# A fused eight-layer hybrid block on eight cores: one gelu chunk of the ternary feed-forward squared on ScalarE, the mean square summed from three terms in one PSUM bank

## The chip, the cores and the metric

The kernel runs on all 8 cores of one Trainium2 chip. Each core works on one sequence of 256 tokens with 128 features, and no core talks to another. The metric is the device time in microseconds of the slowest core; lower is better.

## What is computed

Eight layers with residuals, each behind a layer norm: causal attention (A), the ternary feed-forward (F), an attention with 16 heads and a context matrix (B), the same feed-forward again (f), linear plus windowed attention (C), a mixture of experts (D), six layers of linear attention with a small feed-forward (E), the mixture again (d). The change lies in the feed-forward:

```python
def _ternary_linear(x, w):
    alpha = jnp.mean(jnp.abs(w))
    w_t = jnp.sign(w) * (jnp.abs(w) > 0.5 * alpha)
    rms = jnp.sqrt(jnp.sum(x * x, axis=-1, keepdims=True)) / jnp.sqrt(d)
    return jnp.einsum('bsd,fd->bsf', x / (rms + 1e-8), w_t)
h = gelu(_ternary_linear(x, w_up))        # 128 -> 512 features
x = x + _ternary_linear(h, w_down)        # 512 -> 128 features
```

The second `rms` is taken over the 512 gelu outputs of a token. That sum of squares is what the change computes in another way.

## The kernel before

Every engine has its own hand-written program (the blocks of `hybrid_program`), and they meet by semaphores that only count up. A `wait_ge` holds its engine and all that is queued behind it there. The order of the phases is A, F, B, f, C, D, six times E, d. A `link` makes VectorE wait for its own last result.

The tokens are two tiles of 128 (T = 2), the 512 hidden features four chunks of 128 (NF = 4). In a feed-forward (`ffn(n, key)` in each engine's program, n = 0 for F, 1 for f) the work runs so:

- TensorE transposes the normalised x (`ln_transpose`, with dummies ahead of it), multiplies by the ternary upper weights into four banks (`f_h`), and then, chunk by chunk, by the lower weights (`wdnT`) into two banks `y`, one for each token tile. Behind the third chunk's y matmuls it adds up the squares over the features: a matmul with the squares `f_sq` as weights and a column of `ones`, one output column for each token tile. It does so for both pairs of chunks there, and then the last chunk's y matmuls.
- ScalarE takes gelu of each chunk out of PSUM into `f_hT` (L1527), and then loads the table for Exp ahead of the next phase (`load_table`, L1520).
- VectorE squares each chunk and adds two and two (L957, all its tensor_tensor operations are recorded there); then it scales the sums out of PSUM (L1116), waits for GpSimd to take the square root (L1808), adds 1e-8, inverts (L1119, L1120) and adds the scaled y to x (L1123). In F it makes the ternary lower weights just ahead of the squares, in f it prepares weights of phase E there.

In the trace `f_hT` and `f_sq` are parts of the buffer called turns, and all eight PSUM banks are ps. Matmuls of `mm` are L351, transposes L364. An f32 matmul is two records, of a weight load (PEld) and a matmul (PE) each.

PSUM has eight banks. `claim` hands them out in a ring (`ring["banks"]`): the next user of a bank waits on TensorE for the semaphore that says that the last user's result has been read (`freed_by`). Some claims name their banks: in `prepare_d`, which stands between f and C, `gate_c` is put in the last bank, with `moe_up` ahead of it and `up_c` behind it from the ring; in C the scores take turns in banks 0 to 2 (`score_banks`), the outputs in 3 and 4, and after the first spreads the ring is banks 5 to 7. `spread_out(i)` of C makes the keys and queries of four heads in PSUM; ScalarE copies the queries out (L1588, semaphore `c_spread`), and `window_scores(i)` multiplies them by the keys.

`keep_busy(o, n)` issues n matmuls of `ident` by `ident` whose result nobody reads (the dummies).

Of the kernel before, what the change touches and what calls it, by code (L numbers as in the profile page):

```python
# [14 lines left out]
ALU = mybir.AluOpType  # L15
ACT = mybir.ActivationFunctionType
# [5 lines left out]
T = SEQ // P  # L22
# [8 lines left out]
FF = 512  # L31
NF = FF // P
# [32 lines left out]
def x_sum_after(key, tile):  # L65

    return T * PHASES.index(key) + tile + 1
# [38 lines left out]
def hybrid_program(nc, w, out):  # L106
    with ExitStack() as ctx:
        def sb(name, shape, dt=F32):
            return ctx.enter_context(nc.sbuf_tensor(name, shape, dt))
# [21 lines left out]
        ones = sb("ones", [P, P])  # L131
# [83 lines left out]
        f_hT, f_sq = take(NF, SEQ), take(NF, SEQ)  # L215
        f_r = sb("f_r", [P, 4, T])
# [60 lines left out]
        def S(name):  # L277
            if name not in sems:
                sems[name] = ctx.enter_context(nc.semaphore(name))
            return sems[name]  # L280
# [8 lines left out]
        def claim(pe, name, sem, value, among=None):  # L289
            banks = among or ring["banks"]  # L290
            taken[banks] = taken.get(banks, -1) + 1
            b = banks[taken[banks] % len(banks)]
            if b in freed_by:
                pe.wait_ge(*freed_by[b])
            freed_by[b] = (S(sem), value)
            where[name] = b
            return ps[:, b, :]

        def bank(name):
            return ps[:, where[name], :]  # L300
# [5 lines left out]
        def tile_cols(t):  # L306
            return slice(t * P, (t + 1) * P)
# [41 lines left out]
        def _(pe):  # L349
            def mm(o, lhsT, rhs, start=True, stop=True):  # L350
                return pe.matmul(o, lhsT, rhs, start=start, stop=stop, skip_group_check=True)  # L351
# [6 lines left out]
            def ln_transpose(u, busy=7):  # L358
                for t in range(T):
                    o = claim(pe, ("ln", u, t), f"ln_xT{t}", u + 1)  # L360
                    if t == 0:
                        keep_busy(o, busy)
                    pe.wait_ge(S("ln_xn"), xn_count(u) + t + 1)
                    pe.transpose(o[:, 0:P], xn[:, t, :], ident[:, :]).then_inc(S("ln_T"), 1)  # L364
# [4 lines left out]
            def up(u, outs, lhsT, done):  # L369

                order = [(0, 0), (1, 0), (0, 1), (1, 1)] + [(c, t) for c in range(2, NF) for t in range(T)]
                for c, t in order:
                    if c == 0:
                        wait_xnT(u, t)
                    last = mm(outs(c, t)[:, tile_cols(t)], lhsT(c), xnT[:, tile_cols(t)])
                    if t == T - 1:
                        last.then_inc(S(done), 1)
# [73 lines left out]
            def ffn(n, key):  # L451
                u = LN_OF[key]
                ln_transpose(u, (13, 14)[n])
                pe.wait_ge(S("f_w"), 1)
                hidden = [claim(pe, ("f_h", n, c), "f_gelu", n * NF + c + 1) for c in range(NF)]
                up(u, lambda c, t: hidden[c], lambda c: wupT[:, tile_cols(c)], "f_h_mm")
                y = [claim(pe, ("f_y", n, t), "x_sum", x_sum_after(key, t)) for t in range(T)]
                ss = [claim(pe, ("f_ss", n, t), "f_ms", n + 1) for t in range(T)]

                def squares(pair):  # L460
                    pe.wait_ge(S("f_sq"), n * NF // 2 + pair + 1)
                    for t in range(T):
                        last = mm(ss[t][:, 0:1], f_sq[:, pair, tile_cols(t)], ones[:, 0:1], pair == 0, pair == NF // 2 - 1)
                    last.then_inc(S("f_ss_mm"), 1)

                pe.wait_ge(S("f_w"), 2)
                for c in range(NF):
                    pe.wait_ge(S("f_gelu"), n * NF + c + 1)
                    for t in range(T):
                        last = mm(y[t][:, 0:P], f_hT[:, c, tile_cols(t)], wdnT[:, c, :], c == 0, c == NF - 1)  # L470
                        if c == NF - 1:
                            last.then_inc(S("f_y_mm"), 1)
                    if c == NF // 2:
                        squares(0)
                    if c == NF - 2:
                        squares(1)

            def phase_b():
                u = LN_OF["B"]
# [461 lines left out]
        def _(dve):  # L941
            own = [0]

            def link(ins):

                own[0] += 1
                ins.then_inc(S("dve_own"), 1)
                dve.wait_ge(S("dve_own"), own[0])
# [7 lines left out]
            def tt(o, a, b, op):  # L956
                return dve.tensor_tensor(o, a, b, op)  # L957

            def ln_stats(u, src, arrived):

                first = own[0]
                own[0] += 2 * T
                for t in range(T):
                    arrived(t)
                    dve.bn_stats(st[:, t, :], src[:, t, :]).then_inc(S("dve_own"), 1)
                for t in range(T):
                    dve.wait_ge(S("dve_own"), first + t + 1)
                    dve.bn_aggr(mv[:, t, :], st[:, t, :]).then_inc(S("dve_own"), 1)
                dve.wait_ge(S("dve_own"), own[0])
                if u in TWIN:  # L970

                    eps2 = TWIN[u][0]
                    dve.tensor_scalar(var_eps[:, 1, :], mv[:, :, 1], 1.0 + eps2, eps2 * LN_EPS, ALU.mult, ALU.add)
                elif u in (LN_OF["F"], LN_OF["f"]):
                    dve.tensor_copy(var_eps[:, 1, :], mv[:, :, 1])
                dve.tensor_scalar(var_eps[:, 0, :], mv[:, :, 1], LN_EPS, None, ALU.add).then_inc(S("ln_var"), 1)  # L976
# [110 lines left out]
            def ffn(n, key):  # L1087
                u = LN_OF[key]
                ln_stats(u, x, x_ready(key))
                if n == 0:  # L1090

                    ternary(0)
                else:
                    prepare_d()

                dve.wait_ge(S("f_roots"), n + 1)
                link(dve.scalar_tensor_tensor(out=root[:, 2, :], in0=root[:, 0, :], scalar=1e-8, in1=root[:, 1, :],
                                              op0=ALU.mult, op1=ALU.add))
                link(dve.reciprocal(root[:, 3, :], root[:, 2, :]))
                ln_apply(u, x, root[:, 3, :])  # L1100
                ln_turned(u)
                if n == 0:
                    ternary(1)
                else:
                    center_outputs(0)
                for pair in range(NF // 2):
                    for i in range(2):
                        c = 2 * pair + i
                        dve.wait_ge(S("f_gelu"), n * NF + c + 1)
                        last = tt(f_sq[:, pair + 2 * i, :], f_hT[:, c, :], f_hT[:, c, :], ALU.mult)  # L1110
                    link(last)
                    tt(f_sq[:, pair, :], f_sq[:, pair, :], f_sq[:, pair + 2, :], ALU.add).then_inc(S("f_sq"), 1)

                dve.wait_ge(S("f_ss_mm"), NF // 2 * (n + 1))
                for t in range(T):
                    last = dve.tensor_scalar(f_r[:, 0, t:t + 1], bank(("f_ss", n, t))[:, 0:1], 1.0 / FF, None, ALU.mult)  # L1116
                last.then_inc(S("f_ms"), 1)
                dve.wait_ge(S("f_pow"), n + 1)
                link(dve.tensor_scalar(f_r[:, 2, :], f_r[:, 1, :], 1e-8, None, ALU.add))  # L1119
                link(dve.reciprocal(f_r[:, 3, :], f_r[:, 2, :]))  # L1120
                for t in range(T):
                    dve.wait_ge(S("f_y_mm"), T * n + t + 1)
                    dve.scalar_tensor_tensor(out=x[:, t, :], in0=bank(("f_y", n, t))[:, 0:P], scalar=f_r[:, 3, t:t + 1],  # L1123
                                             in1=x[:, t, :], op0=ALU.mult, op1=ALU.add).then_inc(S("x_sum"), 1)
# [363 lines left out]
        def _(act):  # L1488
# [29 lines left out]
            def load_table(function):  # L1518

                act.activation(table_use[:, :], neg_half[:, 0, 0:1], function)  # L1520

            def ffn(n, key):
                load_table(ACT.Gelu)
                ln_out(LN_OF[key])
                for c in range(NF):
                    act.wait_ge(S("f_h_mm"), n * NF + c + 1)
                    act.activation(f_hT[:, c, :], bank(("f_h", n, c))[:, 0:SEQ], ACT.Gelu).then_inc(S("f_gelu"), 1)  # L1527
                load_table(ACT.Exp)

            def phase_b():  # L1530
# [431 lines left out]
```

## Time and profile before

| | us |
|---|---|
| median of 3 runs | 209.4 |
| the runs | 206.02, 209.4, 223.58 |
| the profiled execution, its own time | 207.26 |
| its span, slowest core | 205.5 |
| spans of the 8 cores | 202.8 to 205.5 |

The span goes from a core's first to its last instruction. Times in rows are microseconds from the start of that core's span, so that the same stage lies at other times on other cores. The page and the timeline show core 6, the slowest, where no other core is named.

### The profile page before, as it was taken

The page shows a single profiled execution, that of the slowest core. Times are in us where ns is not written, and L with a number is a line of the kernel's source. Part 1 is how long each engine was busy: PE and PEld are TensorE (multiplying, and loading weights), DVE is VectorE, ACT ScalarE, POOL GpSimd, SP SyncE. Part 2 cuts the span into 40 slices and gives each one's busy share as a digit, 9 for nine tenths or more (in the row PEclk, how much of TensorE's full clock was granted, in tenths as well). Part 3 has the DMA queues.
Part 4 walks back from the last instruction along what each step waited for, and adds up shares of the span by engine and source line. Part 5 has one row for each costly group of instructions (what it writes and reads, how often), then busy time and mean ns, then how long its engine had stood idle before and what let it go on. Part 6 is the DMA issues. An engine that isn't in the chain of part 4 may idle for free. (4 is left out here: it accounts for less than half of the span.)

```text
span 205.5 us, 3958 instructions; the slowest of 8 cores (202.8 to 205.5 us)
## 1 busy us (share of the span) xinstructions
PE 187.8 (91%) x1409; PEld 161.8 (79%) x1409; DVE 136.1 (66%) x474; ACT 91.5 (45%) x237; POOL 56.1 (27%) x101
## 2 busy tenths in 40 slices
PE   6889998997899999999988999999999999999992
PEld 5678867986858677777977889889988898899781
DVE  3478589858851897854687677557666775572683
ACT  2536056450522599966661332342413323425660
POOL 6238304407240585200304212230232122302120
PEclk9999999999957999999999999999999999999998
DMA  4989995000000000000000000000000000000001
GB/s 74 342 275 331 341 327 176 5 0 2 3 0 0 0 0 3 2 3 0 3 0 0 0 3 0 2 3 0 2 0 3 0 3 2 0 3 0 0 0 29
DMA packets 1859, 9.94 MB, mean 48 GB/s; under 512 B 224, under 2 KB 880, under 8 KB 1456
## 3 DMA queue, kind: packets, MB, share of 16 engines
q1 hardware_dynamic: 1840, 9.69, 15.2%
q8 instruction: 12, 0.20, 0.4%
q14 instruction: 7, 0.06, 0.1%
HBM read 9.56 MB, written 0.13 MB: 47 GB/s over the span
## 5 line engine op out<-in xcount | busy, mean ns | idle before, releaser
L351 PE MATMUL ps<-ident 128*128 128x128 f32 x214 | 33.5, 300 | 2.3 <-POOL ident L1750 1.6
L351 PEld LDWEIGHTS ps<-ident 128*128 128x128 f32 x214 | 30.4, 213 | 4.0 <-POOL ident L1750 1.6
L1808 POOL TENSOR_TENSOR e_rs<-e_var,neg_half 128x1 f32<-128x1 f32 x22 | 12.0, 552 | 58.4 <-DVE e_var L981 58.4
L351 PE MATMUL ps<-xnT,w_e 128*128 128x128 f32 x120 | 17.3, 283 | 1.0 <-ACT xnT L1496 0.2
L351 PEld LDWEIGHTS ps<-xnT,w_e 128*128 128x128 f32 x120 | 14.7, 191 | 2.9 <-issue 2.9
L957 DVE TENSOR_TENSOR z<-ps,z 128x129 f32<-128x129 f32 x24 | 7.0, 291 | 13.2 <-PE ps L351 13.2
L1724 ACT ACTIVATE probs<-ps,e_cols 128x256 f32<-128x256 f32 x24 | 9.4, 475 | 12.7 <-PE ps L351 12.7
L957 DVE TENSOR_TENSOR xnT<-ps,turns 128x128 f32<-128x128 f32 x22 | 6.4, 290 | 10.8 <-PE ps L351 10.8
L1699 ACT ACTIVATE turns<-ps,w_c 128x128 f32<-128x128 f32 x22 | 7.4, 366 | 13.2 <-PE ps L837 8.1
L351 PE MATMUL ps<-w_e,probs 128*128 128x129 f32 x96 | 12.1, 278 | 0.0
L351 PEld LDWEIGHTS ps<-w_e,probs 128*128 128x128 f32 x96 | 11.2, 191 | 0.0
L351 PE MATMUL ps<-ident,e_rs 128*128 128x128 f32 x44 | 9.3, 293 | 0.3
L1707 ACT ACTIVATE probs<-ps 128x256 f32<-128x256 f32 x6 | 2.3, 385 | 16.0 <-PE ps L351 16.0
L1520 ACT ACT_TABLE_LOAD x7 | 9.0, 1283 | 0.1
L1494 ACT ACTIVATE xnT<-ps 128x128 f32<-128x128 f32 x5 | 1.4, 278 | 17.2 <-PE ps L364 17.2
L1808 POOL TENSOR_TENSOR rstd<-var_eps,neg_half 128x2 f32<-128x2 f32 x4 | 2.8, 704 | 19.8 <-DVE var_eps L976 19.8
L351 PEld LDWEIGHTS ps<-ident,e_rs 128*128 128x128 f32 x44 | 6.6, 190 | 2.0 <-issue 1.8
L351 PE MATMUL ps<-w_d,values 128*128 128x128 f32 x64 | 8.1, 275 | 0.0
L351 PEld LDWEIGHTS ps<-w_d,values 128*128 128x128 f32 x64 | 7.9, 192 | 0.2
L1853 POOL TENSOR_TENSOR c_km<-c_kc,quarter 128x1024 fp32r<-128x1024 f32 x3 | 5.6, 1894 | 8.2 <-DVE c_kc L1230 8.2
L351 PE MATMUL ps<-w_e,turns 128*128 128x128 f32 x48 | 7.0, 275 | 0.0
L981 DVE CUSTOM_DVE_ANT_0 zz<-z 128x128 f32<-128x128 f32 x22 | 6.4, 292 | 0.8
(284 smaller groups left out, 487.0 us busy)
## 6 DMA issues: line engine op xcount, KB each, us to landing
w_e<-in_w_e SPq DMA_DIRECT2D x1, 2505.0 KB, 27.8
w_b<-in_w_b SPq DMA_DIRECT2D x1, 2112.0 KB, 12.0
w_e<-in_w_e SPq DMA_DIRECT2D x1, 1670.0 KB, 21.3
w_e<-in_w_e SPq DMA_DIRECT2D x1, 835.0 KB, 17.2
w_d<-in_w_d SPq DMA_DIRECT2D x1, 776.0 KB, 14.2
w_f<-in_w_f SPq DMA_DIRECT2D x1, 512.0 KB, 5.2
w_c<-in_w_c SPq DMA_DIRECT2D x1, 396.5 KB, 12.3
w_a<-in_w_a SPq DMA_DIRECT2D x1, 192.0 KB, 3.6
```

The source lines that it names most:

```text
L351: return pe.matmul(o, lhsT, rhs, start=start, stop=stop, skip_group_check=True)
L957: return dve.tensor_tensor(o, a, b, op)
L981: dve.tensor_tensor_reduce(zz[:, t, :], z[:, t, 0:P], z[:, t, 0:P], 1.0 / P, LN_EPS, ALU.mult, ALU.add, e_var[:, t:t + 1]).then_inc(S("e_v ...
L1494: last = act.activation(xnT[:, 0:P], o, ACT.Copy)
L1520: act.activation(table_use[:, :], neg_half[:, 0, 0:1], function)
L1699: act.activation(e_zw[:, tile_cols(t)], bank((f"e_{name}", l, t))[:, 0:P], ACT.Copy, scale=col(2 * which)).then_inc(S("e_zw"), 1)
L1707: act.activation(e_k[:, :, :].rearrange("p t f -> p (t f)"), bank(("e_k", l))[:, 0:SEQ], ACT.Exp)\
L1724: act.activation(e_h[:, c, :], bank(("e_u", l, c))[:, 0:SEQ], ACT.Prelu, bias=e_cols[:, l % 2, c:c + 1], alpha=LEAKY)\
L1808: return pool.tensor_tensor(o, a, half, ALU.pow)
L1853: pool.tensor_tensor(c_km[:, 4 * i:4 * i + 4, :], c_kc[:, i - 1, :].unsqueeze(1).to_broadcast([P, 4, SEQ]), quarter[:, :].unsqueeze(2).to_ ...
```

## The change

The sum of squares comes from three terms in place of two sums of pairs: chunks 0 and 1 are squared and added on VectorE, chunk 2 is squared on VectorE, chunk 3 is squared on ScalarE (`ACT.Square`, before the Exp table is loaded). Both token tiles' sums lie in two columns of one bank, so a feed-forward claims one bank less, and one VectorE operation scales both. Behind the third chunk's y matmuls TensorE issues two dummies in that bank and the first term; the other two terms come behind the last chunk's y matmuls.

```diff
                 y = [claim(pe, ("f_y", n, t), "x_sum", x_sum_after(key, t)) for t in range(T)]
-                ss = [claim(pe, ("f_ss", n, t), "f_ms", n + 1) for t in range(T)]
-
-                def squares(pair):
-                    pe.wait_ge(S("f_sq"), n * NF // 2 + pair + 1)
+                ss = claim(pe, ("f_ss", n), "f_ms", n + 1)
+
+                def squares(c):
                     for t in range(T):
-                        last = mm(ss[t][:, 0:1], f_sq[:, pair, tile_cols(t)], ones[:, 0:1], pair == 0, pair == NF // 2 - 1)
-                    last.then_inc(S("f_ss_mm"), 1)
+                        last = mm(ss[:, t:t + 1], f_sq[:, c, tile_cols(t)], ones[:, 0:1], c == 0 and t == 0, c == NF - 1)
+                    return last
...
-                    if c == NF // 2:
+                    if c == NF - 2:
+                        keep_busy(ss, 2)
+                        pe.wait_ge(S("f_sq"), (NF - 2) * n + 1)
                         squares(0)
-                    if c == NF - 2:
-                        squares(1)
+                pe.wait_ge(S("f_sq"), (NF - 2) * (n + 1))
+                squares(NF - 2)
+                pe.wait_ge(S("f_sq_act"), n + 1)
+                squares(NF - 1).then_inc(S("f_ss_mm"), 1)
...
-                for pair in range(NF // 2):
-                    for i in range(2):
-                        c = 2 * pair + i
-                        dve.wait_ge(S("f_gelu"), n * NF + c + 1)
-                        last = tt(f_sq[:, pair + 2 * i, :], f_hT[:, c, :], f_hT[:, c, :], ALU.mult)
-                    link(last)
-                    tt(f_sq[:, pair, :], f_sq[:, pair, :], f_sq[:, pair + 2, :], ALU.add).then_inc(S("f_sq"), 1)
-
-                dve.wait_ge(S("f_ss_mm"), NF // 2 * (n + 1))
-                for t in range(T):
-                    last = dve.tensor_scalar(f_r[:, 0, t:t + 1], bank(("f_ss", n, t))[:, 0:1], 1.0 / FF, None, ALU.mult)
-                last.then_inc(S("f_ms"), 1)
+                def square(c):
+                    dve.wait_ge(S("f_gelu"), n * NF + c + 1)
+                    return tt(f_sq[:, c, :], f_hT[:, c, :], f_hT[:, c, :], ALU.mult)
+
+                square(0)
+                link(square(1))
+                tt(f_sq[:, 0, :], f_sq[:, 0, :], f_sq[:, 1, :], ALU.add).then_inc(S("f_sq"), 1)
+                square(NF - 2).then_inc(S("f_sq"), 1)
+
+                dve.wait_ge(S("f_ss_mm"), n + 1)
+                dve.tensor_scalar(f_r[:, 0, :], bank(("f_ss", n))[:, 0:T], 1.0 / FF, None, ALU.mult).then_inc(S("f_ms"), 1)
...
+                c = NF - 1
+                act.wait_ge(S("f_gelu"), n * NF + c + 1)
+                act.activation(f_sq[:, c, :], f_hT[:, c, :], ACT.Square).then_inc(S("f_sq_act"), 1)
                 load_table(ACT.Exp)
```

## Rows read from the trace of the kernel before

**Rows 1.** Page, part 1: busy time, share of the span, instructions.

```profile
PE 187.8 (91%) x1409; PEld 161.8 (79%) x1409; DVE 136.1 (66%) x474; ACT 91.5 (45%) x237; POOL 56.1 (27%) x101
```

**Rows 2.** Cores: span and mean granted TensorE clock of each.

```profile
core 0: 204.0 us, clock 0.995
...
core 3: 204.4 us, clock 0.987
...
core 6: 205.5 us, clock 0.980
```

**Rows 3.** Timeline, core 6, first feed-forward (start, length, engine, line, operation).

```profile
17.77 2.35 DVE L957 TENSOR_TENSOR turns<-turns 128x256 f32<-128x256 f32 x6
...
18.27 1.50 PE L351 MATMUL ps<-w_f,turns 128*128 128x128 f32 x12
18.87 1.28 ACT L1520 ACT_TABLE_LOAD   x1
...
19.61 1.17 PE L351 MATMUL ps<-ones,turns 128*128 128x1 f32 x8
...
20.82 0.22 DVE L1116 TENSOR_SCALAR f_r<-ps 128x1 f32<-128x1 f32 x2 [0.70 <-PE ps L351]
...
21.13 0.70 POOL L1808 TENSOR_TENSOR f_r<-f_r,pos_half 128x2 f32<-128x2 f32 x1 [0.71 <-DVE f_r L1116]
```

**Rows 4.** Timeline, core 6, the layer norm behind the first feed-forward.

```profile
21.06 3.65 PEld L351 LDWEIGHTS ps<-ident 128*128 128x128 f32 x32
...
24.50 0.60 DVE L1002 TENSOR_SCALAR xn<-x,mv,rstd 128x128 f32<-128x128 f32 x2 [0.81 <-POOL rstd L1808]
...
24.90 0.65 PE L364 MATMUL ps<-ident,xn 128*128 128x128 f32 x2
```

**Rows 5.** Timeline, core 6, second feed-forward.

```profile
53.06 1.50 PE L351 MATMUL ps<-w_f,turns 128*128 128x128 f32 x12
...
54.74 0.61 PE L351 MATMUL ps<-ones,turns 128*128 128x1 f32 x4 [0.17 <-DVE turns L957]
...
55.87 0.61 PE L351 MATMUL ps<-ones,turns 128*128 128x1 f32 x4 [0.52 <-DVE turns L957]
...
56.51 0.22 DVE L1116 TENSOR_SCALAR f_r<-ps 128x1 f32<-128x1 f32 x2 [0.70 <-PE ps L351]
```

**Rows 6.** Timeline, core 0, from the second feed-forward's squares to phase C.

```profile
57.74 0.61 PE L351 MATMUL ps<-ones,turns 128*128 128x1 f32 x4 [0.52 <-DVE turns L957]
...
58.39 0.22 DVE L1116 TENSOR_SCALAR f_r<-ps 128x1 f32<-128x1 f32 x2 [0.70 <-PE ps L351]
...
58.83 1.12 PE L351 MATMUL ps<-w_d,fc_c 64*128 64x512 f32 x2
...
59.88 1.35 PE L351 MATMUL ps<-w_d,center 128*128 128x8 f32 x4
...
60.48 0.17 ACT L1576 ACTIVATE gate_c<-ps 128x8 f32<-128x8 f32 x1
...
61.07 1.95 PE L351 MATMUL ps<-ident 128*128 128x128 f32 x16
...
62.85 0.38 PE L364 MATMUL ps<-ident,xn 128*128 128x128 f32 x2
```

**Rows 7.** Timeline, core 0, first scores of phase C.

```profile
66.95 1.30 ACT L1588 ACTIVATE c_spread<-ps 128x512 fp32r<-128x512 f32 x2 [1.33 <-PE ps L351]
...
67.69 0.38 PE L351 MATMUL ps<-window_bf,ident_bf 128*128 128x512 bf16 x1
...
69.39 0.56 DVE L1254 TENSOR_REDUCE c_max<-ps 128x2 f32<-128x384 f32 x1 [0.36 <-PE ps L351]
```

**Rows 8.** Timeline, core 6, first transposes of phase C.

```profile
64.25 0.39 PE L364 MATMUL ps<-ident,xn 128*128 128x128 f32 x2
```

**Rows 9.** Windows, core 6, PE: busy, (instructions), granted clock, DMA share, GB/s.

```profile
58.00:58.50 0.50, 0.50 (x1) 0.50 0.00 0
```

**Rows 10.** Groups by line, ScalarE: count, busy us, mean ns, idle before.

```profile
L1671 ACT ACTIVATE values<-values 128x256 f32<-128x256 f32 x8 | 3.2, 442 | 0.0
```

## The prediction

> **What bounds the kernel now.** First the busy times: TensorE is busy 91% of the span, VectorE 66% [rows 1]. So what lengthens TensorE's instruction stream, or makes it wait, is a suspect anywhere; two VectorE operations less per feed-forward are a gain only where TensorE waits for them. Then the cores [rows 2]: the slowest, core 6, has 205.5 us at a granted clock of 0.980, core 0, with 0.995, has 204.0. The profiled execution took 207.26 us, so 1.76 us lie around the span. Then the timeline of the two feed-forwards, which aren't alike. In the first, 12 records of y matmuls start at 18.27 and the one-column matmuls follow at 19.61 without a gap [rows 3]: 12 records in 1.34 us, 0.112 us each. In the second TensorE stands idle twice ahead of the squares, for VectorE [rows 5]. In both the order behind is fixed: last one-column matmul, mean square on VectorE (20.82), power on GpSimd (21.13), reciprocal, sum into x, next layer norm [rows 3, 4]. This chain sets the end of the stage; the dummies of the next layer norm (32 records from 21.06) run out at 24.71, ahead of xn at 24.50 + 0.33 and the transposes at 24.90 [rows 4].
>
> **What a one-column matmul costs.** An f32 matmul is two records. 12 records of 128 columns take 1.50 us [rows 3], 4 of one column 0.61 [rows 5]; the 8 more cost 0.89, again 0.111 each. 32 dummies take 3.65 [rows 4], also 0.112 when the last's own length is taken off. So a column less buys nothing: each record has the weight load's pitch, and the last one ends some 0.27 us after its start (0.61 less 3 x 0.112).
>
> **First feed-forward.** Before, 8 one-column records come ahead of the mean square, and the last chunk's 4 y records lie behind them, under the power. After, the order from 19.61 on is: 2 dummies (4 records), first term (4), last y chunk (4), second term (4), third term (4): 20 records. The last starts at 19.61 + 19 x 0.112 = 21.74, ends at 22.01, and the mean square starts 0.04 later as today (group end 20.78, start 20.82): 22.05 for 20.82, +1.23 [rows 3]. Neither square holds it up: VectorE's six operations take 2.35 us from 17.77, 0.39 each, so the third product is ready at 19.34; ScalarE's gelu is done at 18.87 and a Square of 128x256 out of SBUF takes 0.44 [rows 10], done near 19.4, wanted at 21.40. The mean square becomes one operation for two (0.22 us [rows 3]); one of them is about half with its start, I take -0.06 (bounds -0.03 and -0.11). Net +1.17. The lower bound is what stays if the one-column records run under others: 8 records of dummies and y alone, +0.9; the upper 1.3. TensorE then gets to the layer norm's dummies 12 records (1.34) later, they run out near 25.4 or 26.0, and xn comes at 24.83 + 1.17 = 26.0: still covered, with next to nothing to spare.
>
> **ScalarE's queue.** Behind Square stands the Exp table load, 1.28 us at 18.87 [rows 3]; it moves by some 0.5 us and its next user is the turned layer norm behind 24.90 [rows 4]: hidden. Square ran eight times between relus under the sigmoid table without a load of its own [rows 10], so I take none here. One load by itself would also be hidden: 18.87 + 1.28 + 0.44 = 20.59, against 21.40. The Trainium skill, "ScalarE: Activation LUTs", section "What ACT_TABLE_LOAD costs", puts a switch of table set at about 2.66 us in all, the load and a drain, and its rules say to keep multiplications on VectorE. By that price a switch would have Square done near 22.0 in the first stage, 0.6 us late, and as much in the second; the trace shows 1.28 for the load alone.
>
> **Second feed-forward.** The 12 y records start at 53.06 and end their issue at 54.40; then 20 records without a gap, as the first sum (54.7, just ahead of the 54.74 of today) is ready when the dummies are through at 54.85. Last start 56.53, end 56.80, mean square 56.84 for 56.51 [rows 5]: +0.33, less 0.06, is +0.27 (bounds 0.1 and 0.45). The wait for VectorE was about 1 us, and what fills it is 8 more records ahead of the mean square besides the 4 moved y records.
>
> **Between the second feed-forward and C: the banks.** The change claims one PSUM bank less per feed-forward, and the ring of eight hands every later claim another bank. Followed claim by claim in the code, up to phase B nothing that binds changes. Behind the second feed-forward moe_up comes to bank 6 for 0, and up_c to bank 7 for 1; bank 7 is where gate_c is put by name. So up_c now waits until ScalarE has copied gate_c out. On core 0, counted from the second pair of squares (57.74) [rows 6]: the stream of 32 records from 2.81 us ahead of it (55.87 - 53.06 [rows 5]) brings moe_up to 57.74 - 2.81 + 3.58 = 58.51 for 58.83, 0.32 earlier; gate_c's copy ends at 60.48 + 0.17 - 0.32 = 60.33, up_c starts near 60.37, for 59.88 + 0.22 = 60.10 today. Queued behind it are the layer norm's dummies (61.07) and C's transposes (62.85), which follow them at once: +0.27. VectorE's own chain comes 0.27 later too, so C starts +0.27, once, not twice.
>
> **In C** the first scores are put in bank 0. Before, bank 0 was last used by the first spread of queries; after, by the second. The two copies on ScalarE take 1.30 us from 66.95, so the first ends near 67.6, when the scores start (67.69), and the second at 68.25 [rows 7]: +0.63. Queued behind the wait are the next spreads, scores and C's softmax on VectorE, which already waits 0.36 us for scores at 69.39. I take it whole; if later slack takes it up it is 0. The other claims of C, D, E and the last mixture wait for things long done.
>
> **Sum**: 1.17 + 0.27 + 0.63 = +2.07 us a core, bounds 1.1 and 2.4.
>
> **The clock works the other way.** Core 6 has a stretch at half clock, 1.2 GHz for 2.4 [rows 9], beginning a little behind 57 after the idle times of [rows 5], and its transposes come 64.25 - 55.87 = 8.38 us behind the second pair of squares [rows 8], against 62.85 - 57.74 = 5.11 on core 0 [rows 6]: 3.27 us lost. Core 3's 0.987 is a shorter such stretch, costing about half. Core 6 leads core 0 by 1.87 us there and ends 1.5 behind. After the change TensorE has no gap from 53.06 to 57, the work ahead of that stretch; I expect it gone. Then the slowest core is core 0: 204.0 + 2.07 + 1.76 = 207.8 us, beside 207.26. The runs shown fit this reading: 204.0 + 1.76 = 205.8 (206.02 measured), and with the loss on a late core 209.0 (209.4, the median).
>
> **Rivals.** (1) The stretch stays on the cores that are early there, as core 6: 205.5 + 2.07 + 1.76 = 209.3. For it: idle at the layer norms ahead of 53 is untouched; 0.22. (2) It falls on a late core, since the new waits at up_c (0.3 us) and at C's first scores (0.6) add idle: a short one gives 209.5, a long one 204.0 + 2.07 + 3.27 + 1.76 = 211.1, slower by 1.9%, and by over 2% with 0.3 us more; it decides from the point where half clock covers the whole of prepare_d and the dummies. Against: core 0 goes through the same place at full clock now [rows 6]; 0.16. (3) C's bank wait is taken up by slack: 207.2; 0.08. (4) The intended gain: TensorE has room, the mean square waits for VectorE's last add, and two operations (0.78) and the 0.06 go from each stage: 204.0 - 1.68 + 1.76 = 204.1. Against it stands the gapless stream of [rows 3]; 0.04. (5) Square brings a table load of its own: by the row it is hidden in both stages, and the time stays 207.8; 0.04. By the figure of the Trainium skill ("ScalarE: Activation LUTs", above) the same case would give near 209.0.
>
> **How the numbers follow.** Forecast 207.8 with 0.46, its own range 206.9 to 208.5. The rivals take 0.54, most of them above. The range 206.4 to 210.6 takes in the forecast with its bounds, (1), the short form of (2), (3) and (5), and leaves out the long form of (2) and (4), with what run-to-run spread adds. Two per cent, about what a measurement of this kernel tells from no change, is 4.1 us: faster by more 0.03, within 0.87, slower by more 0.10.
>
> **What the profile after would show.** Right: in both feed-forwards 4 dummies, then one-column records in groups of 4, 4 and 4 with y between, all at 0.112; the mean square some 3.8 us behind the first y record in both (2.55 and 3.45 today) [rows 3, 5]; a wait ahead of up_c for ScalarE; the first scores behind the second query copy; no half clock near 58. Wrong: TensorE waiting for a square ahead of the third term, a second table load in a feed-forward, one-column records closer than 0.1 us, or a span that is set by half clock elsewhere.

## The result

The changed kernel took 226.46 us as the median of 5 runs (225.78 to 227.83), the kernel before beside it 207.6 us (5 runs: 205.87, 206.02, 207.6, 209.4, 223.58). The ratio reported is 1.0992, 95% interval 1.0883 to 1.11: slower. I had said 207.8. The ratio is formed only from runs whose two dies took about the same time, two of the changed kernel's five.

That ratio isn't the price of the edit. The cores of the changed kernel's profiled execution (time 226.46) fall into two kinds:

```profile
core 0: 204.4 us, clock 1.000
core 1: 207.7 us, clock 0.987
core 2: 221.1 us, clock 0.862
core 3: 222.8 us, clock 0.859
core 4: 223.1 us, clock 0.859
core 5: 224.7 us, clock 0.859
core 6: 207.7 us, clock 0.992
core 7: 206.1 us, clock 0.992
```

Four cores are near the forecast, four are 14 to 18 us longer than the median of these, at a lower mean clock. The windows of core 5 show when (columns as in [rows 9]), and the PEclk row of the page, in tenths, shows the same for its whole span:

```profile
32.00:33.00 1.00, 1.00 (x6) 0.98 0.77 301
33.00:34.00 1.00, 1.00 (x4) 0.81 0.70 301
34.00:60.00 26.00, 25.21 (x174) 0.81 0.01 3
60.00:190.00 130.00, 123.53 (x866) 0.80 0.00 1
...
195.00:220.00 25.00, 23.52 (x173) 1.00 0.00 1
```

```profile
PEclk9999998888868888888888888888888888899999
```

For some 160 us TensorE was granted 0.81 of full speed. In each of the changed kernel's five runs one to three of the pairs (0, 1), (2, 3), (4, 5) had it, in one run of before's five (223.58) the time was as long. So a number of this study is only understood with the granted clock beside it: I call a core at a mean clock of 0.93 or more undisturbed, and a run with such a long stretch anywhere a run at 0.81.

**The steps themselves** are read on core 0, which is at full clock in these stages in both executions. First feed-forward after the change, answering to [rows 3, 4]:

```profile
18.75 1.50 PE L351 MATMUL ps<-w_f,turns 128*128 128x128 f32 x12
19.36 0.42 ACT L1532 ACTIVATE turns<-turns 128x256 f32<-128x256 f32 x1
19.80 1.28 ACT L1522 ACT_TABLE_LOAD   x1
...
20.09 0.61 PE L351 MATMUL ps<-ident 128*128 128x128 f32 x4
...
20.54 0.51 PE L351 MATMUL ps<-ones,turns 128*128 128x1 f32 x4
...
20.90 0.69 PE L351 MATMUL ps<-w_f,turns 128*128 128x128 f32 x4
...
21.43 0.95 PE L351 MATMUL ps<-ones,turns 128*128 128x1 f32 x8
...
22.42 0.16 DVE L1119 TENSOR_SCALAR f_r<-ps 128x2 f32<-128x2 f32 x1 [2.61 <-PE ps L351]
...
26.44 0.65 PE L364 MATMUL ps<-ident,xn 128*128 128x128 f32 x2 [0.38 <-DVE xn L1005]
```

The mean square comes 3.67 us behind the first y record (2.55 before), the transposes 7.69 behind it (24.90 - 18.27 = 6.63 before): +1.06. VectorE waits 2.61 us for TensorE, not TensorE for a square. The layer norm's dummies no longer reach to xn: the transposes wait 0.38 us for it. Second feed-forward and the way to C, answering to [rows 6]:

```profile
54.61 1.50 PE L351 MATMUL ps<-w_f,turns 128*128 128x128 f32 x12
...
57.29 0.95 PE L351 MATMUL ps<-ones,turns 128*128 128x1 f32 x8
...
58.28 0.16 DVE L1119 TENSOR_SCALAR f_r<-ps 128x2 f32<-128x2 f32 x1 [1.75 <-PE ps L351]
...
59.83 0.17 ACT L1581 ACTIVATE gate_c<-ps 128x8 f32<-128x8 f32 x1
60.05 1.12 PE L351 MATMUL ps<-w_d,center 128*128 128x512 f32 x2 [0.44 <-ACT gate_c L1581]
...
62.80 0.38 PE L364 MATMUL ps<-ident,xn 128*128 128x128 f32 x2
```

From y to C's transposes 8.19 us; on core 0 of before, where y starts at 54.95, 62.85 [rows 6] less 54.95 is 7.90: +0.29. First scores of C, answering to [rows 7], and below them two more rows of core 0 of before, its y records and its first reduction of scores:

```profile
66.91 1.30 ACT L1593 ACTIVATE c_spread<-ps 128x512 fp32r<-128x512 f32 x2 [1.34 <-PE ps L351]
...
68.36 0.38 PE L351 MATMUL ps<-window_bf,ident_bf 128*128 128x512 bf16 x1 [0.78 <-ACT c_spread L1593]
...
69.00 0.69 DVE L1253 TENSOR_REDUCE c_max<-ps 128x4 f32<-128x512 f32 x1 [1.03 <-PE ps L351]
```

```profile
54.95 1.50 PE L351 MATMUL ps<-w_f,turns 128*128 128x128 f32 x12
...
68.34 0.69 DVE L1251 TENSOR_REDUCE c_max<-ps 128x4 f32<-128x512 f32 x1 [0.33 <-PE ps L351]
```

The scores start 1.45 us behind the start of the copies for 0.74: +0.71, and VectorE's wait for them grows from 0.33 to 1.03. (The 0.36 of [rows 7] belongs to the third reduction.) Together 1.06 + 0.29 + 0.71 = 2.06, for +2.07 forecast.

### The profile page after: what moved, and what is told of

Read it like the earlier page. It is cut to its first block and busy times, and to the rows that moved or that the text cites. A ratio compares the mean times of both kernels' runs of the same rounds, so it can differ in the third digit from the quotient of the medians.

```text
span 224.7 us, 3984 instructions; the slowest of 8 cores (204.4 to 224.7 us)
## 1 busy us (share of the span) xinstructions
PE 207.7 (92%) x1425; PEld 182.0 (81%) x1425; DVE 135.4 (60%) x468; ACT 93.1 (41%) x239; POOL 55.9 (25%) x101
## 5 line engine op out<-in xcount | busy, mean ns | idle before, releaser
L351 PE MATMUL ps<-ident 128*128 128x128 f32 x222 | 37.5, 315 | 1.6 <-POOL ident L1755 1.6
L351 PEld LDWEIGHTS ps<-ident 128*128 128x128 f32 x222 | 33.9, 227 | 3.3 <-POOL ident L1755 1.6
L351 PE MATMUL ps<-xnT,w_e 128*128 128x128 f32 x120 | 19.6, 310 | 2.5 <-DVE xnT L960 2.1
L351 PEld LDWEIGHTS ps<-xnT,w_e 128*128 128x128 f32 x120 | 16.9, 216 | 4.7 <-issue 4.7
L351 PE MATMUL ps<-w_e,probs 128*128 128x129 f32 x96 | 13.4, 300 | 0.0
L351 PEld LDWEIGHTS ps<-w_e,probs 128*128 128x128 f32 x96 | 12.7, 214 | 0.1
L351 PEld LDWEIGHTS ps<-w_d,values 128*128 128x128 f32 x64 | 8.7, 207 | 0.3
L351 PE MATMUL ps<-ident,e_rs 128*128 128x128 f32 x44 | 8.4, 313 | 0.0
L351 PE MATMUL ps<-w_e,turns 128*128 128x128 f32 x48 | 8.0, 302 | 0.0
L351 PE MATMUL ps<-turns,values 128*32 128x128 f32 (+1 forms) x128 | 7.6, 374 | 0.0
```

## The experiments

Eighteen kernels ran, in five series. Kernels of one series ran on one chip beside the same runs of before. Two questions: what the edits cost where the clock is full, and whether the 0.81 comes of the change.

**First series.** One part of the change left out of it, or alone in before.

The changed kernel without its dummies:

```diff
-                        keep_busy(ss, 2)
```

> The change without its two dummies per feed-forward; all else as changed. On an undisturbed core each feed-forward's mean square comes 0.45 us sooner in the first and up to 0.3 sooner in the second than in the changed kernel, so the span there is some 1.5 us over the kernel before. Theory D (the denser TensorE stream ahead of phase B brings the clock of 0.81 from 32 us on): the clock falls on clearly fewer cores, most runs near 208 us. Theory B (the other order of PSUM banks from phase B on brings it): unchanged, near 226. Theory L (phase B starting later brings it): B starts 0.7 instead of 1.1 us later, so fewer but not none.

The changed kernel with its ring put back, by a claim that nobody uses:

```diff
+                claim(pe, ("f_ss_spare", n), "f_ms", n + 1)
```

> The change with one more bank claimed and left unused in each feed-forward, so that every later claim has the bank it had before. Sum theory of the prediction: the wait ahead of up_c and the wait ahead of C's first scores are gone, 0.9 us less on an undisturbed core than the changed kernel. Theory B: the clock of 0.81 is gone and the time is near 208.5. Theories D and L: it stays, near 225.

Before, with two dummies behind the third chunk's y matmuls in both feed-forwards:

```diff
+                        keep_busy(ss[0], 2)
```

> The kernel before with two dummies ahead of the first sum of squares in each feed-forward, nothing else. On an undisturbed core +0.45 us, all in the first feed-forward. Theory D: half of the added TensorE records are here (4 of 8 per feed-forward), so the clock of 0.81 comes in a good part of the runs. Theory B: never more than in the kernel before, near 208. Theory L: B starts 0.45 later, so in some.

Before, with the second sum behind the last y chunk in both:

```diff
-                    if c == NF - 2:
-                        squares(1)
+                squares(1)
```

> The kernel before with the second sum of squares behind the last chunk's y matmuls: no record added, phase B starts 0.45 us later on every core. Undisturbed core +0.45 us. Theory D: no more of the clock of 0.81 than in the kernel before. Theory L: it comes in a part of the runs, as in the kernel before with dummies. Theory B: no more than before.

Measured: without dummies 227.74 us (6 runs), old ring 226.06 (4), before with dummies 223.28 (4), before with the other order 223.0 (6), before itself 225.56 (7, 224.18 to 227.33). Every one of the 27 runs was at 0.81, the seven of before too. So the chip can give it to any of these kernels, and theories D, B and L can't be told apart here by whether it comes. The medians of the undisturbed cores part the kernels: 206.25 without dummies, 205.15 with the old ring, 204.65 and 203.1 for the two variants of before, 203.5 for before. They are rough, because a core's first feed-forward starts anywhere from 18.0 to 22.0 us behind its first instruction, whatever the kernel; distances within a profile repeat to some 0.05 us. By these, both variants of before miss the +0.45 expected of them: the mean square of the first feed-forward comes 2.77 us behind y for 2.55, in both, and the transposes 6.86 for 6.63, so +0.23. And leaving out the dummies gains nothing in the second feed-forward, where up to 0.3 was expected (3.62 and 3.66 for 3.67).

**Second series**, on a chip where before had no run at 0.81 in 29 (of the others, one of 12 runs with the order alone, 216.95 us, and one of 4 with 8 dummies fewer, 218.28, had two pairs of cores at a mean clock near 0.90, and none of the 12 of the changed kernel). The changed kernel again, no edit:

> The changed kernel again, beside runs of the kernel before. Theory C (the clock of 0.81 belongs to the chip and the moment, and met the changed kernel by chance in the first comparison): it comes as often in both kernels, the times of the two differ by about the 2 to 3 us of an undisturbed core. Theory D, B or L (the change brings it): it comes in nearly all runs of the changed kernel and clearly less often before, 226 against 208.

Before, with the second sum behind the last y chunk in the second feed-forward alone:

```diff
-                    if c == NF - 2:
+                    if c == NF - 2 + n:
                         squares(1)
```

> The kernel before with the second sum of squares behind the last chunk's y matmuls in the second feed-forward alone: nothing added, the y matmuls fill the time in which TensorE waited for VectorE. Theory of the half clock (the idle time ahead of the squares there brings the stretch of 0.5 near 58 us): that stretch is gone, the slowest undisturbed core some 1.5 us shorter than before, near 206 where the clock of 0.81 stays away. Rival (the idle times of the layer norms bring it): no change.

The whole change in the second feed-forward alone:

```diff
-                ss = [claim(pe, ("f_ss", n, t), "f_ms", n + 1) for t in range(T)]
+                if n == 0:
+                    ss = [claim(pe, ("f_ss", n, t), "f_ms", n + 1) for t in range(T)]
...
+                    return
+                ss = claim(pe, ("f_ss", n), "f_ms", n + 1)
```

> The change in the second feed-forward alone, the first as before. Sum theory: an undisturbed core is 1.1 us shorter than in the changed kernel, 1.0 longer than before. Theories D and L: phase B is reached as before, so the clock of 0.81 comes no more often than before. Theory C: as often as in both others.

Before, with 8 dummies for 16 ahead of phase B's layer norm:

```diff
-                ln_transpose(u, 16)
+                ln_transpose(u, 8)
```

> The kernel before with 8 dummies for 16 ahead of phase B. Theory D: with 16 records less ahead of phase B the clock of 0.81 comes clearly less often than in the kernel before on the same chip. Theory C: as often. The half clock may come in B, as TensorE stands idle 1.8 us there, up to 3 us lost on a core.

| | median us (runs) | ratio to before | undisturbed cores |
|---|---|---|---|
| before | 209.53 (29) | | 204.4 |
| changed | 209.58 (12) | 1.0055 [1.0026, 1.0084] | 206.75 |
| f order only | 207.99 (12) | 0.9967 [0.9926, 1.0007] | 203.95 |
| change in f only | 209.37 (10) | 1.0017 [0.9973, 1.0061] | 205.6 |
| 8 dummies ahead of B | 208.71 (4) | | 204.6 |

This is the chip that measures the edit: 209.58 us, inside my range. The ratio, half a per cent, takes only six of before's 29 runs; the medians of all runs don't differ. Cores at a mean clock of 1.00 have 204.7 (8) for 202.9 (46) before: +1.8, so the edit costs a core about what was forecast, and before loses nearly that much more by its clock: its slowest core has a mean of 0.965 to 0.973 in most runs, that of the changed kernel 0.978 to 0.992. The changed kernel's cores are now much alike; one of them:

```profile
core 7: 207.5 us, clock 0.992
```

A clock of 0.992 is a stretch at half clock of 1.7 us lost, between 60 and 66 us on seven of eight cores; core 2 has it at 8 to 12. Windows of core 7 of this kernel:

```profile
56.00:60.00 4.00, 4.00 (x35) 1.00 0.02 4
60.00:64.00 4.00, 3.56 (x10) 0.70 0.00 0
```

On before it is 3.4 us lost, on few cores; windows of its core 2:

```profile
50.00:57.00 7.00, 5.85 (x43) 1.00 0.01 2
57.00:64.00 7.00, 7.00 (x22) 0.52 0.00 0
```

In the order-only kernel TensorE has one wait of 0.17 us in the second feed-forward in place of two (0.17 and 0.52 [rows 5]). Its core 1, from the y records on, without half clock (201.4 us, clock 1.000):

```profile
53.18 1.50 PE L351 MATMUL ps<-w_f,turns 128*128 128x128 f32 x12
54.86 0.61 PE L351 MATMUL ps<-ones,turns 128*128 128x1 f32 x4 [0.17 <-DVE turns L957]
...
55.98 0.61 PE L351 MATMUL ps<-ones,turns 128*128 128x1 f32 x4
```

One core of eight (4, from 61 to 65) still has the short stretch. The kernel with the change in f alone shifts the ring by one bank only, and another bank then binds: gate_c has to wait for moe_up's copy. Its core 0, that wait and the clock behind it:

```profile
59.98 1.70 PE L351 MATMUL ps<-w_d,center 128*128 128x8 f32 x4 [0.69 <-ACT moe_up L1615]
```

```profile
60.50:64.50 4.00, 4.00 (x18) 0.57 0.00 0
```

Five of its cores have half clock there. At full clock (core 1) the transposes come 8.34 us behind y and C's scores 4.92 behind these, 13.26 for 12.74 before: +0.5, where +1.0 was expected. The other bank makes a cheaper wait; the 1.2 us between the medians of the undisturbed cores contain the half clock. With 8 dummies fewer ahead of B the half clock comes there, on five cores at 25 to 31 us; core 6:

```profile
26.50:29.50 3.00, 3.00 (x7) 0.50 1.02 337
```

**Third series**, on a third chip. The changed kernel once more, no edit:

> The changed kernel a third time. Theory C: within 1% of the kernel before wherever the clock of 0.81 meets both or neither; if it comes here, to both alike. Theories D and L: 0.81 clearly more often in the changed kernel than in the kernel before.

With the old ring, and without the dummies, by the edits of the first series:

> The change with one more bank claimed in each feed-forward, on another chip. Sum theory: 0.9 us less on an undisturbed core than the changed kernel. If the wait ahead of up_c, in which TensorE stands idle, brings the half clock at 60 to 65 us that seven of eight cores of the changed kernel had, that stretch is gone on most cores and another 1.7 us with it: near 207 where the changed kernel has 209.5. Rival (it comes of the layer norms' idle times): the stretch stays and only 0.9 us go.

> The change without its two dummies per feed-forward, on another chip. Sum theory: an undisturbed core 0.6 us shorter than in the changed kernel, 0.45 of it in the first feed-forward. Of the half clock at 60 to 65 us it should take nothing away, as the wait ahead of up_c stands.

Before, with the order of the second feed-forward as in the order-only kernel and both sums in one bank (the other bank claimed and left), so that one operation scales them:

```diff
-                for t in range(T):
-                    last = dve.tensor_scalar(f_r[:, 0, t:t + 1], bank(("f_ss", n, t))[:, 0:1], 1.0 / FF, None, ALU.mult)
-                last.then_inc(S("f_ms"), 1)
+                dve.tensor_scalar(f_r[:, 0, :], bank(("f_ss", n, 0))[:, 0:T], 1.0 / FF, None, ALU.mult).then_inc(S("f_ms"), 1)
...
```

> The kernel before with the second sum behind the last y chunk in the second feed-forward alone, both token tiles' sums in one bank and scaled by one operation, and the second bank claimed and left unused. Against the kernel before: 0.06 us twice from the one operation, and the half clock near 58 gone, so 1 to 2 us less in the slowest core. If it is only noise that the order alone measured 0.9967, no difference.

Measured: 227.21 changed (6), 225.53 old ring (6), 226.06 without dummies (6), 222.56 (8) for the last, before 223.99 (11, 206.02 to 224.9; two runs without 0.81). The ratios given for the old ring (1.0883 [1.0674, 1.1092]) and without dummies (1.0974 [1.0782, 1.1166]) set runs at 0.81 against before's runs without it, and measure no edit. The undisturbed cores do: 207.15 changed, 203.85 old ring, 206.45 without dummies, 202.7 for the last, 203.0 before. The ring is the larger part. On core 3 of the old-ring kernel up_c doesn't wait, stands in one group with gate_c, and C's scores come 1.48 us behind the queries' first matmul (67.69 - 66.22 = 1.47 on core 0 of before):

```profile
54.55 1.50 PE L351 MATMUL ps<-w_f,turns 128*128 128x128 f32 x12
...
59.16 1.35 PE L351 MATMUL ps<-w_d,center 128*128 128x8 f32 x4
...
62.31 0.65 PE L364 MATMUL ps<-ident,xn 128*128 128x128 f32 x2
...
65.95 0.70 PE L351 MATMUL ps<-c_split,pick_q 128*128 128x512 f32 x2 [0.34 <-DVE c_split L961]
...
67.43 0.38 PE L351 MATMUL ps<-window_bf,ident_bf 128*128 128x512 bf16 x1
```

Without the dummies the wait and the half clock stay, here on core 2, where the same two records take 1.85 us for the 1.12 at full clock:

```profile
60.40 1.85 PE L351 MATMUL ps<-w_d,center 128*128 128x512 f32 x2 [0.44 <-ACT gate_c L1580]
```

```profile
60.00:64.00 4.00, 3.60 (x12) 0.58 0.00 0
```

**Fourth series**, for what was open: does the change make the 0.81 likelier?

> The changed kernel once more, beside the kernel before. Chance theory (the granted clock of 0.81 from near 33 to near 193 us on pairs of cores falls by chip and moment, and not by kernel): the share of runs with it is the same as that of the kernel before, within what a dozen runs can tell, whatever that share is on this chip; runs without it 209.0 to 210.0 where before has 206 to 209.5, runs with it 226 to 228 where before has 223.5 to 225.5. Odds theory (the change makes it likelier): nearly every run of this kernel has it, and at most two thirds of the runs of before.

The kernel before itself, under another name:

> The kernel before under another name, nothing changed: how far two samples of one program differ here. Chance theory: its share of runs with the stretch of 0.81 differs from that of the kernel before as much as the other kernels' shares do. Odds theory: it has the same share as before, clearly below that of the changed kernel. Ratio to before 1.00, within the run-to-run spread of whatever mixture the chip gives.

The whole change in the first feed-forward alone (the edit of the second series with `n == 1`):

> The change in the first feed-forward only; the second as before, so that the ring of banks is shifted by one bank and not by two. Both theories, on undisturbed cores: +1.1 us for the first feed-forward's chain, and no wait of up_c on the copy of gate_c as in the changed kernel unless the shift by one brings another; the half clock near 57 to 64 us stays on some cores as before, since the gap in the second feed-forward is as before. Odds theory: since the 0.81 stretch starts ahead of the second feed-forward, this kernel shares the changed kernel's odds. Chance theory: the odds of before.

The order of the second feed-forward alone, again:

> Before, with the second sum behind the last y chunk in the second feed-forward only; up to 53 us it is the kernel before. Runs without 0.81: 0.5 to 1.8 us below before, since no long half-clock stretch stands near 57 to 64 us. Odds theory: it must have the odds of before for the stretch that starts at 33 us, as nothing ahead of it differs. Chance theory: the same.

Measured: 226.64 changed (7), 224.92 before itself (8), 226.99 first only (6), 223.68 f order (8), before 225.08 (11). The ratios of 1.0771 [1.0694, 1.0848], 1.0745 [1.0656, 1.0835] and 1.062 [1.0562, 1.0677] for changed, first only and f order again set runs at 0.81 against runs without. That before under another name gives 224.92, with the pair 2, 3 at 0.81 and the rest undisturbed in its profile, shows it at its plainest; the first die:

```profile
core 0: 202.7 us, clock 0.994
core 1: 203.0 us, clock 1.000
core 2: 220.3 us, clock 0.864
core 3: 220.3 us, clock 0.864
```

Counting in every run the pairs of cores (of four) with a mean clock under 0.91, and putting together the kernels that have the whole first feed-forward of the change, or it but for its dummies or its bank, against those that have before's order there:

| chip of call | first feed-forward changed | as before |
|---|---|---|
| first | 2.80 pairs a run (10 runs) | 2.00 (7) |
| third | 2.28 (18) | 1.42 (19) |
| fourth | 2.62 (13) | 1.74 (27) |

In 20,000 shuffles of the runs among the kernels within each chip the gap was as large once at most. All 41 runs with the changed first feed-forward were at 0.81, 48 of the 53 others. In the first comparison it was 5 of 5 against 1 of 5. The two variants of before in the first series, which have a part of the change there, are in neither column: 1.75 pairs a run with the dummies, 2.50 with the order, in 4 and 6 runs. So where the long stretch comes at all, the kernels with the changed first feed-forward have 0.8 to 0.9 more of the four pairs at 0.81. That is a count and not a cause: the columns were made up after the runs were seen, runs that follow each other aren't independent draws, and in the fourth series the gap is that of the first-only kernel (3.33); the changed kernel has 2.00 there, and the order-only kernel, whose first feed-forward is that of before, 2.12.

Where only the short form comes, the count goes the other way. A pair with some 15 us at 0.81 has a mean clock of 0.986 or less on both of its cores (a long stretch at half clock on each would look alike). Of such pairs the second series has 53 of 116 in before and 9 of 48 in the changed kernel.

**Fifth series**, for what in the first feed-forward does it. Before, with the second sum behind the last y chunk there alone:

```diff
-                    if c == NF - 2:
+                    if c == NF - 1 - n:
                         squares(1)
```

> The kernel before with the second sum of squares behind the last y chunk in the first feed-forward only: 4 records of 0.112 us more ahead of the mean square, so +0.45 us there, the second feed-forward as before. Stream theory (what raises the odds of the 0.81 stretch at 33 us is TensorE's stream in the first feed-forward, the y matmuls ahead of the sums): pairs of cores with the long stretch per run some 0.5 to 1 above those of before on the same chip. Delay theory (what counts is that phase B starts later against the moment at which the clock is lowered): a shift of 0.45 us brings less than half of that. Undisturbed cores +0.4 us.

Before, with three products more on VectorE ahead of the mean square there:

```diff
                 dve.wait_ge(S("f_ss_mm"), NF // 2 * (n + 1))
+                if n == 0:
+                    for i in range(3):
+                        link(tt(f_sq[:, i, :], f_hT[:, i, :], f_hT[:, i, :], ALU.mult))
```

> The kernel before with three more products (128x256, 0.39 us each, results unused) on VectorE between the sums and the mean square of the first feed-forward: phase B starts some 1.2 us later, as in the changed kernel, and TensorE's order is that of before; it idles about 1 us more ahead of the layer norm's transposes. Delay theory: 0.5 to 1 pairs of cores more per run with the long 0.81 stretch than before. Stream theory: as many as before or fewer. Undisturbed cores +1.2 us, and a stretch of half clock near 25 to 30 us on some cores, since idle is added there. If the chip has no such stretches at all, both kernels say nothing on it.

Inconclusive: it was the fourth series' chip, but no run of any kernel was at 0.81 for long now (209.11 before in 17 runs, 209.96 in 6 and 209.23 in 12). The delay costs about what was expected: undisturbed cores 206.0 for 204.7, a ratio of 1.0071 [1.0028, 1.0114] with three of before's 17 runs; the medians of all runs hardly differ. The order alone leaves the undisturbed cores at 204.75, where +0.4 was expected. Its core 0 shows why: the last four one-column records start behind four y records and end the sum 2.78 us behind y, 0.23 later and not 0.45:

```profile
18.03 1.50 PE L351 MATMUL ps<-w_f,turns 128*128 128x128 f32 x12
...
20.27 0.50 PE L351 MATMUL ps<-ones,turns 128*128 128x1 f32 x4
...
20.81 0.22 DVE L1116 TENSOR_SCALAR f_r<-ps 128x1 f32<-128x1 f32 x2 [0.93 <-PE ps L351]
```

Both still show a short form of the 0.81, from 34 or 35 to 49 or 50 us on one pair; core 0 of the delayed kernel:

```profile
35.00:50.00 15.00, 14.37 (x99) 0.82 0.01 3
```

By the mean clocks, before has 33 such pairs of 68, the order alone 10 of 24, the delayed kernel 11 of 48. What moves the odds of either form stays open.

## Why the prediction was wrong

**The step that failed** is the last line of the section on the clock: "Then the slowest core is core 0: 204.0 + 2.07 + 1.76 = 207.8 us, beside 207.26." It took full and half clock for all that TensorE is granted, and explained 206.02 and 209.4 out of the three runs shown, but not 223.58. The third level, 0.81 for 160 us, costs a core 14 to 19 us, seven times the whole edit or more; one of the three runs in front of me had such a time, and I gave slower by over 2% a chance of 0.10. One run in three would have been the start for that chance, before any effect of the change. In the comparison all five runs of the changed kernel had it and one of five of before, so the time was 226.46. Whether the change or the moment made that difference the runs don't show; they only count it, as above.

**The sum.** One-column records are as dear as full ones: right. 20 records behind the first twelve, 0.112 us each; without the two dummies the mean square of the first stage comes 3.22 us behind y on core 2 of the third series' kernel without them (19.57 and 22.79), 0.45 less than 3.67 for four records less. First feed-forward 1.06 for 1.17, second 0.29 for 0.27, C's scores 0.71 for 0.63.

**Where the first feed-forward's 0.11 went.** It is a misreading: the last one-column record ends 0.17 us after its start (0.95 less 7 x 0.112), not 0.27. And the stream of [rows 3] wasn't gapless. The eight one-column records took 1.17 us there and take 0.95 in the changed kernel; the last four, which take 0.61 behind a wait [rows 5], started near 20.78 - 0.61 = 20.17, just behind VectorE's last add (17.77 + 2.35 = 20.12). So TensorE waited some 0.22 us in there, too little to be marked, and 12 records more ahead of the mean square cost 1.34 - 0.22 = 1.12, as the two variants of before paid 0.23 for four. For the way behind the mean square I had counted 12 records more ahead of the layer norm's dummies as well; they are 8, since y's last four were ahead of them already. So the dummies start 0.67 later and not 1.34 (3.46 us behind y for 2.79) and run out before xn, where I had it "still covered".

**The second feed-forward.** The size was right, and so was the wait of up_c; what VectorE's later chain costs by itself came out smaller. With the old ring and all of the rest of the change the transposes come 62.31 - 54.55 = 7.76 us behind y, 0.14 below before's 7.90, as TensorE's stream has moved forward. But the second of them now waits for VectorE (0.65 us for the two, 0.38 before), and C's scores come 67.43 - 54.55 = 12.88 behind y, for 67.69 - 54.95 = 12.74 before and 68.36 - 54.61 = 13.75 in the changed kernel. So of 1.01 us up to C's scores the later mean square is 0.14 and the banks are 0.87. In the order-only kernel it is 12.73: its gain is the clock's alone.

**The clock near 58.** "After the change TensorE has no gap from 53.06 to 57 ... I expect it gone" was half right. The form that loses 3.4 us is gone. But a stretch of 1.7 us comes some 3 us later, now on nearly every core, as in rival 2, which named the wait at up_c as its reason and 209.5 as its time: 209.58 on the second chip. Counted over the undisturbed cores of all profiles, half clock between 57 and 66 us has 19 of 22 where up_c waits (the changed kernel, with and without dummies), 2 of 28 where nothing waits and the order is the new one (the old ring, the order alone), and 15 of 38 with the second feed-forward and the banks of before. So both go with it: the order takes it away and the bank brings it back; the kernel with a wait of 0.69 at gate_c has it on five of eight. The wait is not enough by itself, as core 0 of the first profile has the same 0.44 and stays at full clock. I gave that rival 0.16, against it that core 0 went through the same place at full clock; that core had no wait there then.

**ScalarE's queue.** Right: Square takes 0.42 us, and both kernels have seven table loads. The Trainium skill ("ScalarE: Activation LUTs", "What ACT_TABLE_LOAD costs") prices a switch at about 2.66 us; Square brought none of its own, and of the seven in both kernels the traces show the load, 1.28 us each, and not the rest of that price.

**The other rivals.** That the stretch stays on early cores (209.3) and the intended gain (204.1) both fell: no undisturbed core of the changed kernel's profiles has the long form near 58, and TensorE had only 0.22 us of room in the first stage. That C's bank wait is absorbed fell too; VectorE waits for those scores 0.70 us longer.

**What would be faster.** The order of the second feed-forward alone, in before: 207.99 for 209.53 (0.9967 [0.9926, 1.0007]), 223.68 for 225.08 and 224.92 on the fourth series' chip; with the single scaling 222.56 for 223.99. Each is below before. But only the first compares like with like, and its interval takes in 1; the others are medians of runs nearly all at 0.81. That either is faster isn't shown.

## What to carry to other kernels

A run of before that lies 8% above the others is a case with a chance and a price, and wants a place among the rivals even if nothing in the change touches it; after that, compare undisturbed cores. Count the matmul records, not their columns: a one-column f32 matmul costs TensorE the same 0.112 us a record as a full one. A group of records that takes longer than its count says hides a wait, even if none is marked. One claim less in a ring of banks shifts every later claim; follow the ring to the first bank that is named by hand, because the wait it makes there (0.44 us) can also bring the clock down (1.7 us, on 19 of 22 cores).

## What the hardware showed that I had not expected

- TensorE's granted clock has a level of 0.81 beside 1.00 and 0.50. It came on pairs of cores, (0, 1) to (6, 7), from 32 to 34 us, just as the last weights arrive (301 GB/s at 33 us on core 5 and 3 behind 34), and ended near 190 to 195, while TensorE was as busy as before; one pair of the first series had it from 104 us on. In the second and fifth series it lasted some 15 us instead. The Trainium skill ("TensorE: Matmul & The Clock Gate", Part 1) has a peak-current limit that takes a whole die to 13/16 of its clock once three of its cores run dense matmuls, and holds it while the load lasts. The 0.81 agrees; the scope does not here: core 2 and 3 of before itself had it while 0 and 1 ran at 0.994 and 1.000, and it ended with the load still on.
- Whether it comes depends on chip and moment: none of before's 29 runs on one chip, 7 of 7 on another, and on a fourth 9 of 11 in one series and none of 17 in the next.
- 0.81 of the clock made y's 12 records 1.77 us for 1.50, but a core with 160 us of it only 14 to 19 us longer, and not 30, the loss if every microsecond were bound by TensorE's clock.
- Half clock came without a long idle time of TensorE ahead of it: on core 7 of the changed kernel's first profile no matmul between 54 and 60 us has a wait long enough to be marked in the timeline, the next is up_c's 0.44 us, and its group at 60.19 already takes 2.08 us for 1.12.
